# Writing out the software pipelines of a three-layer tower from first to last batch

## What was changed

The straight part now covers all n iterations, so the loop is not emitted, and every batch index, address and wait is a constant. The work of the engines and its order stay. SyncE's loop of stores and two short GpSimd loops don't go through the helper and stay loops.

```diff
             depth = max(lag for _, lag in stages)
-            head = -(-(depth + 2) // unroll) * unroll
+            head = n
 
             def edge(i):
                 for stage, lag in stages:
```

## The program it belongs to

```python
# 1: token layer
x1 = emb[x] + pos_enc
attn = softmax((x1 @ Wq + bq) @ (x1 @ Wk + bk).T / sqrt(512))
x3 = global_layernorm(x1 + (attn @ (x1 @ Wv + bv)) @ Wo + bo)
h  = global_layernorm(x3 + relu(x3 @ W1 + b1) @ W2 + b2)
# 2: causal attention, softmax over the query axis
n = layernorm(h)
h = h + n + (softmax(masked(q @ k.T), axis=1) / sqrt(128)) @ v
# 3: feed-forward with merged experts
m = layernorm(h)
g = mean over tokens of (relu(m @ gfc1.T + gb1) @ gfc2.T + gb2)     # 8 gates a batch
W1m, b1m, W2m, b2m = W + sum over e of g[b, e] * tv_W[e]            # per batch
res = m + relu(m @ W1m.T + b1m) @ W2m.T + b2m
out = h + layernorm(res) * lng + lnb
```

## The kernel as it stood

| | |
|---|---|
| time, median of 3 runs | 306.01 us (305.71 to 306.2) |
| profiled execution, its own time | not recorded apart from its span |
| profiled execution, its span | 304.2 us |
| instructions in the span | 6810 |
| busy share PE, PEld, DVE, ACT, POOL | 89%, 80%, 81%, 50%, 55% |
| chain that ended last | PE 64%, DVE 17%, issue 7%, ACT 4%, POOL 3% |
| instruction queues | q8: 11 packets, 0.18 MB; q14: 14 packets, 0.11 MB |
| mean granted clock of TensorE | 0.954 |

### One profiled run, no edit

One profiled execution on the slowest core, in us unless ns is written; L12 is line 12 of the kernel. 1 busy time (PEld: TensorE's weight loads), 2 busy tenths in 40 slices (PEclk: granted clock), 3 DMA queues, 4 the chain that ended last, 5 costly groups with the idle time before them and its releaser, 6 DMA issues.

```text
span 304.2 us, 6810 instructions
## 1 busy us (share of the span) xinstructions
PE 269.7 (89%) x1814; PEld 243.2 (80%) x1814; DVE 246.8 (81%) x755; ACT 150.7 (50%) x419; POOL 167.1 (55%) x240
## 2 busy tenths in 40 slices
PE   5899999969999995277899999998999899999991
PEld 4799999857878883156789998887999899888880
DVE  2898999865668776458899998887769679999995
ACT  2164565642646546357689997643001544444410
POOL 1532327031866747653555554338979577777752
PEclk9999999995999999559999999999979999999997
DMA  6994000000000000000000000000000001111111
GB/s 203 361 426 193 3 0 0 0 0 1 2 0 1 0 0 0 2 1 1 0 3 0 3 0 0 3 1 2 0 3 0 0 3 34 37 36 35 34 51 52
DMA packets 6553, 11.35 MB, mean 37 GB/s; under 512 B 505, under 2 KB 5241, under 8 KB 6145
## 3 DMA queue, kind: packets, MB, share of 16 engines
q1 hardware_dynamic: 6528, 11.06, 10.0%
HBM read 8.96 MB, written 2.10 MB: 36 GB/s over the span
## 4 chain that ended last, share of the span: by engine, by line
PE 64%; DVE 17%; issue 7%; ACT 4%; POOL 3%; DMA 2%; DVEq 1%; SPq 1%; POOLq 0%; ACTq 0%
PE bank L642 5%; PE bank L474 5%; PE bank L492 4%; PE bank L598 3%; PE bank L607 3%; PE bank L526 3%; PE bank L527 3%; PE bank L528 3%; PE bank L483 2%; PE bank L465 2%; DVE qk_s L1174 2%; PE bank L543 2%; PE bank L545 2%; DVE z_all L1154 2%; PE bank L544 2%
## 5 line engine op out<-in xcount | busy, mean ns | idle before, releaser
L1199 POOL TENSOR_SCALAR onehot<-z_all,res 128x256 fp32r<-128x256 int32 x16 | 14.8, 924 | 32.7 <-PE bank L465 25.9
L717 PE MATMUL bank<-w2m,z_all 128*128 (+1 forms) x256 | 32.1, 278 | 0.5 <-DVE z_all L1154 0.5
L1238 POOL TENSOR_TENSOR hid_lo<-hid_act,hid_hi 128x512 fp32r<-128x512 f32 x16 | 20.7, 1299 | 18.4 <-ACT hid_hi L772 14.8
L717 PEld LDWEIGHTS bank<-w2m,z_all 128*128 128x128 f32 x256 | 29.9, 191 | 0.9 <-issue 0.7
L848 ACT ACTIVATE z_all<-bank,b1m 128x256 f32<-128x256 f32 x32 | 13.4, 470 | 31.9 <-PE bank L707 31.9
L705 PE MATMUL bank<-w_hi,x_hi 128*128 128x256 f32 x64 | 19.5, 305 | 3.1 <-POOL x_lo L1300 2.3
L1300 POOL TENSOR_TENSOR x_lo<-w1m,x_hi 128x512 fp32r<-128x512 f32 x16 | 21.0, 1312 | 0.0
L984 DVE TENSOR_SCALAR hid_hi<-bank,nbvec 128x512 fp32r<-128x512 f32 x16 | 12.0, 747 | 10.1 <-PE bank L545 9.0
L746 ACT ACTIVATE probT<-bank 128x512 f32<-128x512 f32 x16 | 9.6, 597 | 19.5 <-PE bank L483 19.5
L642 PE MATMUL bank<-gdiag,tv 128*128 128x128 f32 x128 | 17.4, 294 | 1.2 <-DVE gdiag L1103 1.2
L738 ACT ACTIVATE prob<-bank,nmax 128x256 f32<-128x256 f32 x32 | 14.8, 471 | 7.4 <-DVE nmax L908 7.2
(11 more groups left out here) (229 smaller groups left out, 953.4 us busy)
## 6 DMA issues: line engine op xcount, KB each, us to landing
tv<-in_tv_W SPq DMA_DIRECT2D x2, 2048.0 KB, 17.6
out<-prob SPq DMA_DIRECT2D x16, 128.0 KB, 1.8
z_all<-in_x SPq DMA_DIRECT2D x1, 1024.0 KB, 9.2
later_in<-in_later SPq DMA_DIRECT2D x1, 647.0 KB
z_all<-in_x SPq DMA_DIRECT2D x2, 256.0 KB, 5.2
z_all<-in_x SPq DMA_DIRECT2D x1, 512.0 KB, 7.0
res<-in_ffn SPq DMA_DIRECT2D x1, 512.0 KB, 10.0
res<-in_tables SPq DMA_DIRECT2D x1, 261.5 KB, 2.8
```

The source lines that it names most:

```text
L717: mm = pe.matmul(o_b[u][:, k * P:(k + 1) * P], hid2[:, u, f, k * P:(k + 1) * P], w2m[:, b, f, :], start=(f == 0), stop=(f == FCH - 1))
L1238: pool.tensor_tensor(hid_lo[:, f, :], hid_act[:, k, :], hid_hi[:, f, :].bitcast(F32), ALU.subtract).then_inc(lo_pool, 1)
```

## Expected

Each stage was taken as bound by its pacing engine, TensorE or, in the last stage, VectorE, with only loop-turn cost removable. 0.1 + 0.37, up to 0.5 us off 306.0, gave 305.5 us, range 304.2 to 306.8.

## On the chip

About level: a run takes 0.4% less time than it did.

| | before | after |
|---|---|---|
| time, median of 20 runs | 306.11 us (304.87 to 307.47) | 305.6 us (303.86 to 309.29) |
| ratio after / before | | 0.996, 95% interval 0.9941 to 0.9979 |
| span of the profiled execution | 304.2 us | 302.5 us |
| its own time | not recorded | 304.25 us |
| instructions in the span | 6810 | 6182 |

The kernel is faster by 0.4%, 0.2 to 0.6% by the interval.

What follows compares the result with a forecast made beforehand.

Steps and rivals of the forecast that it cites:

- the sum of 0.47: Whole kernel: 0.1 us from token attention plus 0.37 from causal attention, so up to 0.5 us off 306.0.
- a turn costs nothing there, 0.1 us at most: Token attention: TensorE sets the pace and hides the loop turn; at most 0.01 us a batch, 0.1 in the stage.
- the two-layer network, put at zero: Two-layer stage in the middle: paced by matmuls in a row, so the change was put at zero there.
- up to 0.37 us, if all of the 3.98 us against 3.89 is register work: Causal attention: looped batches take 3.98 us, a written-out one 3.89; gives back 4 x 0.09 if all is register work.
- VectorE is dense, so a cheaper turn frees nothing: Last stage: VectorE sets the pace, instructions back to back at 3.79 us a batch, so a cheaper turn frees nothing.
- The way to the other side: Instruction queues: added code packets come late, four stops of 0.5 us on a pacing engine, 307.5 us; slower 0.17.

## Review

### Why the prediction was right

The forecast was 305.5 us, up to 0.5 us less, with chances of 0.43 for the same time and 0.40 for faster; measured were a median of 305.6 and a ratio of 0.996 (0.9941 to 0.9979). The direction and the kind of cause came out. That the median meets the forecast to 0.1 us is luck: the ratio stands for 1.2 us (0.6 to 1.8), and at equal clock executions were shorter by 0.6 to 0.9. It is luck too that the pieces found, 0.48 us, meet the sum of 0.47: one step failed, and two pieces lay elsewhere than it said.

**The main cause** is the loops' own work, 628 fewer instructions of registers and branches, where an engine had no slack to hide it. The stages of the two profiled executions show 0.48 us of it: 0.11 in the drain of token attention (8.06 to 7.95 us), 0.11 early in causal attention (12.14 to 12.03 us for its second to fifth batch, which were written out before as well, so this piece is an effect of the stages ahead), 0.16 from the first to the tenth gate matmul of causal attention (35.35 to 35.19 us), 0.10 in the merged feed-forward (41.74 to 41.64 us). With one stage written out alone, its piece came and the others did not: attention alone went from its first to its tenth gate matmul in 35.06 us, feed-forward alone its eleven in 41.64, and the two first stages alone the drain in 7.96 and the early batches of attention in 12.04. At equal clock, whole executions on one chip were shorter by 0.6 (upper class of clock) and 0.9 us (lower); the 0.1 to 0.4 us beyond the 0.48 were not located.

**Token attention: a turn costs nothing there, 0.1 us at most.** The pace held, 3.36 us a batch before and after, and five chunks of the two-layer network, put at zero, took 27.65 us before and 27.69 after. One reading was wrong without harm: the batch taken as written out, from 28.68 to 32.04 us, is iteration 8 of TensorE, the first of its loop. The two written-out batches ahead of it took 3.37 us each.

The 0.11 us came from another place. In the loop VectorE ran later behind TensorE by that much, which nothing showed as long as TensorE set the pace. From TensorE's scores to VectorE's negation of their maxima it is 2.15 to 2.16 us in six looped batches in a row before (iterations 9 to 14), 2.04 to 2.05 in the same batches after and in the kernel with only the first two stages written out. In the first looped batch VectorE's next instruction begins 0.19 us after the negation in place of 0.08. In the five batches behind it the late negation also falls behind the start of a GpSimd instruction and takes 0.41 us in place of 0.17. Whether registers or branches make VectorE late is not told apart. One of these batches, GpSimd's row and VectorE's, before and then after:

```profile
40.69 0.92 POOL L1199 TENSOR_SCALAR onehot<-z_all,res 128x256 fp32r<-128x256 int32 x1 [2.45 <-PE bank L465]
...
40.77 0.41 DVE L908 TENSOR_SCALAR nmax<-rmax 128x2 f32<-128x2 f32 x1
```

```profile
40.95 0.93 POOL L1199 TENSOR_SCALAR onehot<-z_all,res 128x256 fp32r<-128x256 int32 x1 [2.44 <-PE bank L465]
...
40.92 0.17 DVE L908 TENSOR_SCALAR nmax<-rmax 128x2 f32<-128x2 f32 x1
```

Once the loop is over, TensorE waits for what VectorE and ScalarE deliver: ScalarE's last exponentials ahead of the transposes waited 0.26 us for VectorE before and 0.15 after. Timeline of TensorE, before and then after: the last scores, the first transposes of the drain, the sums behind it.

```profile
57.86 1.03 PE L474 MATMUL bank<-qk_s 128*128 128x256 f32 x4
58.88 0.66 PE L483 MATMUL bank<-cst,prob 128*128 128x128 f32 x4
...
65.92 0.95 PE L508 MATMUL bank<-res 128*128 128x2 f32 x8
```

```profile
58.12 1.03 PE L474 MATMUL bank<-qk_s 128*128 128x256 f32 x4
59.03 0.66 PE L483 MATMUL bank<-cst,prob 128*128 128x128 f32 x4
...
66.07 0.95 PE L508 MATMUL bank<-res 128*128 128x2 f32 x8
```

From the scores to the transposes it is 1.02 us before and 0.91 after; from there to the sums 7.04 both times. The step had the size by luck and missed the place.

**Causal attention: up to 0.37 us, if all of the 3.98 us against 3.89 is register work.** Nearly all of it was the loop's, be it registers or branches: the four looped batches fell from 15.93 us to 15.66, and to 15.59 with only this stage written out. Written out on TensorE and ScalarE alone they took 15.73, on VectorE and GpSimd alone 15.85; both pairs have a share. The whole change gave part of it back: two of the nine batches from the first to the tenth gate matmul took 4.00 us in both executions of the all-written kernel, where the others took 3.88 or 3.89, and none did with this stage alone (3.92 at most). That leaves 0.16 of 0.29 us there. Why is open; late code is one candidate that no run here tests.

**Merged feed-forward: VectorE is dense, so a cheaper turn frees nothing.** This step failed. The profile shows VectorE busy for the whole of the eleven batches before and after, but they took 41.74 us before and 41.64 after (3.795 and 3.785 a batch), and 41.70 to 41.74 us in every kernel that kept this loop. So a stage on which the profile shows no gap still lost 0.06 to 0.1 us to its loop, and the term put at nothing was about 0.1.

**The way to the other side: the longer code comes late, with four stops of 0.5 us.** The instruction queues moved 31 packets in place of 25, and no such stop shows in the stages read: the largest losses are the batches of 4.00 us, 0.11 each. The Trainium skill, "Runtime: NRT & Kernel Launch", section "Instruction fetch mechanics", says that code streams in ahead of use, mostly hidden, and that a taken branch out of the window costs a fetch. The first half agrees with the trace: the pace of token attention stayed at 3.36 us with its loop written out. Of the second no run here shows anything: token attention crossed the turns of its loop at that pace too, and where turns cost more the runs don't tell a fetch from other work of the loop.

**What the sum left out** is the clock, which differs between executions of one program: on one chip the spans of the kernel before had medians of 303.1 us at a mean clock near 0.96 and 304.8 us below. The two profiled executions differ by 1.24 us for this reason between 66 and 81 us, where the kernel before took 15.20 us and the one after 13.96. Writing out the two stages around it alone left it at 15.50 us, a second execution of the all-written kernel took 15.55, and three kernels that kept the loops ahead of it took 13.97 to 13.99. So this difference isn't the change's doing; whether the change makes the upper class of clock more frequent is open.

The Trainium skill, "Perfetto Trace Analysis", section "Sequencer Loop", says that the sequencer pushes an engine's instructions into a queue and itself executes control instructions. That TensorE's turns in token attention cost nothing at 3.36 us a batch agrees with it. That the pieces measured here are places where such a queue had run empty, or where another engine waited for it, is argued and not shown, as no run shows the queue.

### What to carry to other kernels

Price a loop turn by comparing a batch inside the loop with one in the written-out part of the same trace, stage by stage, and make sure by the iteration number which batch is which: here that gave 0 to 0.1 us a batch, and it held for the pace of token attention and of causal attention. Look past the steady pace too: an engine that the loop makes late shows it in the drain, where it ends the wait. The count of instructions that go is no price: the feed-forward lost 285 and gained 0.1 us, causal attention lost 126 and gained about 0.3. When a change is worth less than the spread of the executions, compare stages between traces, and whole times only in classes of equal clock.

### What the runs showed of the hardware

An instruction of VectorE that takes 0.15 to 0.17 us in most batches took over 1 us in two. Early in causal attention the negation of the maxima (128 x 2) stands both times beside a subtraction of GpSimd, which it does not depend on. From the timelines of the two engines, before and then after, GpSimd's row and VectorE's in the first of these batches:

```profile
141.33 1.26 POOL L1247 TENSOR_TENSOR tv_lo<-tv,tab_hi 128x512 fp32r<-128x512 f32 x1
...
141.44 1.18 DVE L1058 TENSOR_SCALAR nmax<-rmax 128x2 f32<-128x2 f32 x1
```

```profile
140.17 1.27 POOL L1247 TENSOR_TENSOR tv_lo<-tv,tab_hi 128x512 fp32r<-128x512 f32 x1
...
140.40 1.07 DVE L1058 TENSOR_SCALAR nmax<-rmax 128x2 f32<-128x2 f32 x1
```

Both times VectorE ends 0.03 us after GpSimd does (142.62 and 142.59; 141.47 and 141.44). GpSimd began 0.12 us earlier relative to it after, and the negation is shorter by 0.11, which is the early piece of causal attention above. The profile shows why GpSimd began earlier: its work there waited for a statistic of VectorE (L1023). Just ahead of that VectorE went from one instruction (L1017) to the next (L1070) in 0.49 to 0.50 us in the five kernels that looped token attention and the two-layer network ahead, and in 0.41 in the three executions with these written out, though this part of the code is written out in all of them. Why it does is open.
